# A carried attention state kept as 128x32 instead of 128x128, with keys and values prepared on VectorE

**Profiler page.** One profiled execution on the slowest core, in us unless ns is written; L12 is line 12 of the kernel. 1 busy time (PEld: TensorE's weight loads), 2 busy tenths in 40 slices (PEclk: granted clock), 3 DMA queues, 4 the chain that ended last, 5 costly groups with the idle time before them and its releaser, 6 DMA issues.

```text
span 356.8 us, 14243 instructions
## 1 busy us (share of the span) xinstructions
PE 319.1 (89%) x5230; PEld 265.9 (75%) x5230; DVE 266.8 (75%) x581; ACT 220.3 (62%) x474; POOL 244.3 (68%) x292
## 2 busy tenths in 40 slices
PE   0699998799998899999899999999999997999960
PEld 0699665566676667677678999999899996999850
DVE  4993581699998898888707999988777775777730
ACT  1445987466565564555536777656677775777740
POOL 6342182599999899999819999920077675777773
PEclk9999999999999999999969999999999999999996
DMA  8688077224435212121170111111245453444432
GB/s 223 238 290 268 1 182 206 78 61 120 123 109 134 79 47 68 51 78 52 51 239 18 32 38 37 29 29 51 56 67 73 62 68 40 68 69 61 39 31 22
DMA packets 47257, 32.01 MB, mean 90 GB/s; under 512 B 12502, under 2 KB 44886, under 8 KB 46902
## 3 DMA queue, kind: packets, MB, share of 16 engines
q1 hardware_dynamic: 39270, 23.07, 24.1%
q0 software_dynamic: 7504, 7.95, 12.7%
q10 hardware_dynamic: 432, 0.28, 0.4%
HBM read 18.10 MB, written 13.19 MB: 88 GB/s over the span
## 4 chain that ended last, share of the span: by engine, by line
PE 75%; POOL 6%; issue 4%; DMA 3%; ACT 3%; DVE 1%; SPq 1%; POOLq 0%; ACTq 0%; DVEq 0%
PE PS L1043 72%; POOL out L591 4%; POOL small L576 2%; DMA dR<-lbc_scr 1%; PE PS L1087 1%; PE PS L1228 1%; DMA lbc_scr<-C 1%; DMA elb_scr<-C 1%; POOL rows L579 0%; POOLq L127 0%; ACT Z L612 0%; ACT L648 0%; ACT F L742 0%; ACT C L732 0%; POOL x_sb L582 0%
## 5 line engine op out<-in xcount | busy, mean ns | idle before, releaser
L591 POOL DMA_INDIRECT out<-F,ids x44 | 68.3, 1552 | 48.4 <-DVE ids L980 28.6
L1043 PE MATMUL PS<-C 64*32 64x64 f32 (+3 forms) x2816 | 83.2, 265 | 6.3 <-issue 4.3
L1043 PEld LDWEIGHTS PS<-C 64*32 64x32 f32 (+3 forms) x2816 | 57.7, 118 | 29.8 <-issue 15.1
L990 DVE TENSOR_TENSOR F<-F,PS 128x512 f32<-128x512 f32 x76 | 51.5, 684 | 23.5 <-PE PS L1043 12.4
L1043 PE MATMUL PS<-C,W 128*128 128x256 f16 (+1 forms) x534 | 62.3, 273 | 3.4 <-DVE C L984 2.3
L742 ACT ACTIVATE F<-PS 128x512 f32<-128x512 f32 x76 | 45.4, 598 | 24.7 <-PE PS L1043 20.5
L1043 PEld LDWEIGHTS PS<-C,W 128*128 (+1 forms) x534 | 52.1, 99 | 10.4 <-issue 4.4
L996 DVE TENSOR_TENSOR F<-F 128x512 f16<-128x512 f32 x76 | 52.5, 706 | 4.5 <-ACT F L747 1.7
L747 ACT ACTIVATE F<-F 128x512 f16<-128x512 f32 x76 | 47.2, 629 | 12.8 <-DVE F L990 10.2
L687 ACT ACTIVATE C<-PS 128x512 f32<-128x512 f32 x64 | 38.2, 597 | 24.2 <-PE PS L1043 22.6
L1043 PE MATMUL PS<-xh,W 128*128 (+1 forms) x256 | 46.0, 278 | 0.7 <-ACT rows L718 0.4
(11 more groups left out here) (135 smaller groups left out, 555.7 us busy)
## 6 DMA issues: line engine op xcount, KB each, us to landing
F<-w SPq DMA_DIRECT2D x8, 512.0 KB
xsort<-C POOLq DMA_DIRECT2D x1, 2860.0 KB, 9.0
C<-xsort SPq DMA_DIRECT2D x22, 130.0 KB
x_sb<-x SPq DMA_DIRECT2D x8, 256.0 KB, 5.5
k_scr<-C SPq DMA_DIRECT2D x8, 256.0 KB, 3.5
C<-k_scr SPq DMA_DIRECT2D x32, 64.0 KB, 2.3
out<-x_sb SPq DMA_DIRECT2D x16, 128.0 KB, 1.8
C<-elb_scr SPq DMA_DIRECT2D x30, 64.0 KB, 2.2
```

The costliest lines, as they stand in the source:

```text
L591: pool.indirect_dma_start(out, bass.IndirectOffsetOnAxis(ap=ids[:, k:k + 1], axis=0), ysb[:, n % 2, t, :], None, compute_op=ALU.add).then_ ...
L990: dve.tensor_tensor(silu[:, half, :], silu[:, half, :], PS[:, 3 + 4 * half, :], ALU.mult).then_inc(S["f_h"], 1)
L1043: return pe.matmul(out_, lhsT, rhs, start=start, stop=stop)
```

**Old kernel.**

| what | value |
|---|---|
| median of 3 runs | 361.13 us (358.67 to 362.92) |
| the profiled execution's own time | 358.67 us |
| its span in the profile | 356.8 us |
| busy share of the span: TensorE matmul, VectorE, ScalarE, GpSimd | 89%, 75%, 62%, 68% |
| busy of the 20 us from 100 to 120 us: the same four | 18.38, 17.94, 12.08, 18.29 us |
| TensorE on the chain that ended last | 75% |
| granted TensorE clock, mean | 0.981 |

**Reference program.**

```python
def step(S, inputs):
    qb, kb, vb, lb = inputs
    o_inter = jnp.einsum('bhid,bhde->bhie', qb * jnp.exp(lb)[..., None], S)
    A = jnp.einsum('bhid,bhjd->bhij', qb, kb)
    diff = jnp.where(mask, lb[..., :, None] - lb[..., None, :], -jnp.inf)
    A = A * jnp.exp(diff)
    o_intra = jnp.einsum('bhij,bhjd->bhid', A, vb)
    tot = lb[..., -1]
    kd = kb * jnp.exp(tot[..., None, None] - lb[..., None])
    S_new = jnp.exp(tot)[..., None, None] * S + jnp.einsum('bhjd,bhje->bhde', kd, vb)
    return (S_new, o_inter + o_intra)
```

**Modification.** The state and the masked update hold, for each of the 128 key rows, only the 32 columns of their own group of four heads, 128x32 for each half chunk. The update and the readout are made by small array tiles, one for each of the four groups. The decayed keys and the spread values move from GpSimd to VectorE, at the end of the step before. VectorE takes the first half of the scores before the masked update and the second after the first recurrence; ScalarE takes the first exponential ahead of the copy of the output; TensorE takes its exponents ahead of the update, and the next chunk's ahead of scores times values. The loads of chunk 2 are issued before the store of the growth factors. All 22 block numbers are loaded by one instruction, and the routed blocks are written out without a loop.

```diff
@@ carried state
-        state = C.take([P, 2, NS, D])
-        um = C.take([P, 2, NS, D])
+        state = C.take([P, 2, NS, QR])
+        um = C.take([P, 2, NS, QR])
@@ sync: loads of a chunk
             load_keys(chunk(0, 1), 1)
+            def load_next(n):
+                b, cs = n % 2, chunk(n // 2, n % 2)
+                sp.wait_ge(S["pe_a"], n - 1)
+                load_keys(cs, b)
+                sp.wait_ge(S["pe_d"], 2 * n - 2)
+                load_exponents(cs, b)
+            load_next(2)
             sp.wait_ge(S["elb_exp"], 1)
...
-                sp.wait_ge(S["pe_a"], n - 1)
-                load_keys(cs, b)
-                sp.wait_ge(S["pe_d"], 2 * n - 2)
-                load_exponents(cs, b)
+                if n > 2:
+                    load_next(n)
@@ gpsimd
             for n in range(2, NCH):
-                if n == 3:
-                    pool.wait_ge(S["late_v"], NGRP - NEARLY)
                 spread_queries(n)
-                decayed_keys(n)
-                spread_values(n)
                 grown_queries(n - 1)
                 scatter(n - 1)
@@ scalar
+                    if has(0):
+                        decays(0)
                     if has(2):
                         act.wait_ge(S["pe_av"], n - 1)
...
-                    if has(0):
-                        decays(0)
@@ vector
+            def spread_values(n):
+                b, c = n % 2, chunk(n // 2, n % 2)
+                wait(dve, S["pe_av"], n - 1)
+                dve.tensor_copy(v_of(slice(0, P), b), v_sb[:, c, :].rearrange("p (q h e) -> p q h e", q=HQ, h=HQ)
+                                ).then_inc(S["dve_v"], 1)
+            def decayed_keys(n):
+                b, c = n % 2, chunk(n // 2, n % 2)
+                wait(dve, S["pe_u"], n - 1)
+                dve.tensor_tensor(kd[:, b, :].rearrange("p (h d) -> p h d", d=HD),
+                                  k2[:, c, :].rearrange("p (h d) -> p h d", d=HD),
+                                  sdec[:, c, :].unsqueeze(2).broadcast_to([P, H, HD]), ALU.mult
+                                  ).then_inc(S["dve_kd"], 1)
...
                     if has(0):
                         low_w(n)
-                        dve.wait_ge(S["pe_u"], n + 1)
-                        wait(dve, S["dve_s0"], n - 1)
-                        dve.tensor_tensor(um[:, b].rearrange("p s (h e) -> p s h e", e=HD),
-                                          PS[:, 5:7, P:2 * P].rearrange("p s (h e) -> p s h e", e=HD),
-                                          cc("hmask").unsqueeze(1).unsqueeze(3).broadcast_to([P, NS, H, HD]),
-                                          ALU.mult).then_inc(S["dve_um"], 1)
...
                         scores(0)
-                        scores(1)
+                        if n == 0:
+                            scores(1)
+                        dve.wait_ge(S["pe_u"], n + 1)
+                        wait(dve, S["dve_s0"], n - 1)
+                        dve.tensor_tensor(um[:, b].rearrange("p s (k e) -> p s k e", e=HD),
+                                          PS[:, 5:5 + NS, P:P + QR].rearrange("p s (k e) -> p s k e", e=HD),
+                                          cc("hsel").unsqueeze(1).unsqueeze(3).broadcast_to([P, NS, HQ, HD]),
+                                          ALU.mult).then_inc(S["dve_um"], 1)
...
                                                  um[:, b, 0, :], ALU.mult, ALU.add).then_inc(S["dve_s1"], 1)
+                        if n:
+                            scores(1)
...
+                    if 0 < n < NCH - 1:
+                        if n == 1:
+                            dve.wait_ge(S["drained"], NPIECE)
+                            dve.wait_ge(S["late_v"], NGRP - NEARLY)
+                        decayed_keys(n + 1)
+                        spread_values(n + 1)
@@ tensor: a step
-                    pe.wait_ge(S["pool_kd"], n + 1)
-                    pe.wait_ge(S["pool_v"], n + 1)
+                    pe.wait_ge(S["dve_kd"], n + 1)
+                    pe.wait_ge(S["dve_v"], n + 1)
                     wait(pe, S["act_ot"], n - 1)
-                    for s in range(NS):
-                        tok = slice(s * SUB, (s + 1) * SUB)
-                        last = mm(PS[:, 5 + s, P:2 * P].rearrange("p (q h e) -> p q h e", q=HQ, h=HQ),
-                                  kd[tok, b, :], v_of(tok, b))
+                    if known and n == 1:
+                        pe.wait_ge(S["dve_um"], 1)
+                    if not (known and n == 0):
+                        exponents(1)
+                    for q in range(HQ):
+                        rq = slice(q * QR, (q + 1) * QR)
+                        for s in range(NS):
+                            tok = slice(s * SUB, (s + 1) * SUB)
+                            last = mm(PS[rq, 5 + s, P:P + QR].rearrange("p (k e) -> p k e", e=HD),
+                                      kd[tok, b, rq], v_of(tok, b)[:, q])
                     last.then_inc(S["pe_u"], 1)
-                    exponents(1)
...
-                    pe.wait_ge(S["act_sq"], n - 1)
-                    mm(PS[:, 7, D:D + 1], squares[:, b, :], one).then_inc(S["pe_ss"], 1)
...
                     pe.wait_ge(S["pool_qd"], n)
-                    pe.wait_ge(S["dve_p"], 2 * n)
+                if has(2):
+                    pe.wait_ge(S["act_sq"], n - 1)
+                    mm(PS[:, 7, D:D + 1], squares[:, b, :], one).then_inc(S["pe_ss"], 1)
+                if has(1):
                     for s in range(NS):
                         tok = slice(s * SUB, (s + 1) * SUB)
-                        last = mm(PS[:, 5 + s, 0:SUB], state[:, u, s, :], q_dec[:, u, tok], True, False)
+                        for q in range(HQ):
+                            rq = slice(q * QR, (q + 1) * QR)
+                            last = mm(PS[rq, 5 + s, 0:SUB], state[rq, u, s, :], q_dec[rq, u, tok], True, False)
                     last.then_inc(S["pe_i"], 1)
+                if has(-1):
+                    exponents(0, ahead=1)
+                if has(1):
                     for k in range(HQ):
...
                     last.then_inc(S["pe_av"], 1)
-                if has(-1):
-                    exponents(0, ahead=1)
@@ tensor: routed blocks
-            def experts_of(n, count):
-                pe.load(block_expert[:count], expert[0:1, bass.ds(n, count)])
+            def all_experts():
+                pe.load(block_expert, expert[0:1, :])
...
-            loop(pe, (NBLK - 2) // UNROLL, routed)
+            for n in range(1, NBLK - 1):
+                routed(n)
```

More of the change, by code:

```diff
@@ L61 @@
 _at = 0
-for _name, _n in [("ident", P), ("hmask", H), ("hsel", HQ),
+for _name, _n in [("ident", P), ("hsel", HQ),
                   ("rank", P), ("ones", P), ("cum", P), ("suffix", P), ("expand", P), ("grow", P), ("cmask", CG),
@@ L98, in constants @@
     put("blk", np.arange(NBLK)[None])
-    put("hmask", head_of(k) == np.arange(H)[None])
     put("hsel", head_of(k) % HQ == np.arange(HQ)[None])
@@ L529, in grown_queries @@
                                    ).then_inc(S["pool_qd"], 1)
[L531 to L535, removed]
             def spread_queries(n):
@@ L541, in spread_queries @@
                                    cc("hsel").unsqueeze(2).broadcast_to([P, HQ, P]), ALU.mult).then_inc(S["pool_qb"], 1)
[L543 to L549, removed]
             for n in range(2):
@@ L553, in _ @@
                 spread_queries(n)
-                spread_values(n)
-            pool.wait_ge(S["sdec"], 1)
-            for n in range(2):
-                decayed_keys(n)
             grown_queries(0)
@@ L921, in late_values @@
                                   PS[:, late_bank(g), :], 1.0 / WS, None, ALU.mult).then_inc(S["late_v"], 1)
+            def spread_values(n):
[10 more added lines that the diff above has]
+                                  ).then_inc(S["dve_kd"], 1)
+            dve.wait_ge(S["blocks_zero"], 1)
+            dve.wait_ge(S["drained"], NEARLY)
+            for n in range(2):
+                spread_values(n)
+            dve.wait_ge(S["drained"], piece_of(NGRP // 2, 2) + 1)
+            dve.wait_ge(S["sdec"], 1)
+            decayed_keys(0)
+            decayed_keys(1)
             late_values(NEARLY)
@@ L1201, in step @@
                     pe.wait_ge(S["pool_qd"], n)
-                    pe.wait_ge(S["dve_p"], 2 * n)
+                if has(2):
+                    pe.wait_ge(S["act_sq"], n - 1)
+                    mm(PS[:, 7, D:D + 1], squares[:, b, :], one).then_inc(S["pe_ss"], 1)
+                if has(1):
                     for s in range(NS):
                         tok = slice(s * SUB, (s + 1) * SUB)
-                        last = mm(PS[:, 5 + s, 0:SUB], state[:, u, s, :], q_dec[:, u, tok], True, False)
+                        for q in range(HQ):
+                            rq = slice(q * QR, (q + 1) * QR)
+                            last = mm(PS[rq, 5 + s, 0:SUB], state[rq, u, s, :], q_dec[rq, u, tok], True, False)
```

(29 more changed lines are left out.)

**Forecast.** The prediction took VectorE to become the bound of attention, at about 3.35 us a step instead of 3.70: 30 x 0.35 = 10.5 us less. The sum was 361.1 - 10.5 - 2 - 2 = 346.6, say 347 us, range 338 to 356.

**Effect.** Slower: a run takes 18.6% more time than it did.

The changed kernel takes 433.13 us (median of 12 runs, 425.84 to 435.43) against 361.87 us before (12 runs): 1.186 times as long, 95% interval 1.177 to 1.194. The executions of the changed kernel differ in how long TensorE's clock stays low (mean granted clock 0.765 to 0.806), the profiled one, 432.9 us, is among the longer, and the ratio is taken from those with the higher clock.

A forecast was written before the change was run, and what follows sets the result against it.

The forecast's parts named there:

- GpSimd bounds nothing: Attention step: without decayed keys (0.47 us) and value copy (0.29 us), GpSimd's 3.4 us fall to about 2.6.
- a wait of up to 0.38 us: Attention, before the state update's weight loads: TensorE no longer waits for GpSimd's decayed keys, up to 0.38 us a step.
- an estimated 0.2 us of matmul time: Attention, state update and readout: shrinking from 128 columns to 32-column array tiles saves TensorE an estimated 0.2 us.
- the bound at 3.3 us a step: Attention: VectorE stays about 3.3 us a step and becomes the bound, a step of about 3.35 us instead of 3.70.
- 0.45 forecast: Attention step: VectorE gains the decayed keys and the value copy, an estimated 0.45 us together.
- 0.5 forecast together: Attention step: VectorE gives back part of two recurrences and of the masked copy, counted as 0.5 us.
- 2 us less at the start: Kernel start: chunk 2's keys and exponents no longer load behind the 2.29 us store of growth factors, 2 us less.
- 2 us less among the routed blocks: Routed blocks: TensorE's 2.33 us idle where block numbers are loaded again goes, 2 us less.
- The strongest way named for a slower kernel: Attention: VectorE's small operations keep nearly all their cost, 0.45 us added; 3.9 us a step, 367 us; slower overall 0.08.

**Why the prediction was wrong.**

It forecast 347 us; 433 us were measured. The main cause: relieved of keys and values, GpSimd reached its indirect write of rows right behind TensorE's readout, so that from the step at 77 us on the write started 0.25 to 0.33 us into the burst of 64 matmuls of scores times values, where before it had started 1.0 us or more ahead of it. Each such burst took 1.8 to 1.9 us from first to last start instead of 0.87 at the half clock (1.9 instead of 0.64 at the full one), with a stretch of 0.6 us without a matmul start in it, and TensorE's clock was at 0.50 for nearly all of attention. Leaving out that write brought the changed kernel from 433.1 to 379.2 us, 54 of the 71 us lost; moving it ahead of GpSimd's other operation, with all work kept, to 385.6. With the wide state put back, the write alone is the difference between 449.0 (435.9 in the fastest run) and 359.3 us and between clocks of 0.50 and 1.00. The rest of the loss, about 17 us, stays with the write away; there the tiles cost 20 us (379.2 against 359.3).

- "GpSimd bounds nothing" once it has 0.76 us less work. It is the step that failed. As a sum of busy time it was right (GpSimd busy 2.5 us a step, 39.6 us in 16 steps), but a lighter engine does its work at other times, and this one moved a DMA into another engine's burst. Nor was it work alone that was taken off. The copy of the values has to wait for the burst's end and stood ahead of the write, so it had kept the write out of that burst. With keys and values back on GpSimd and all else changed the kernel took 399.3 us and its bursts were whole.
- TensorE would lose a wait of up to 0.38 us and an estimated 0.2 us of matmul time. At the full clock the tiled update takes 0.29 us for 0.49 wide, the tiled readout 0.42 for 0.64, so 0.4 us; but the tiles also have 24 matmul instructions and as many weight loads more in each step, a term that the sum put at nothing, and in all they cost more than they gave. With the write left out of both, the changed kernel took 379.2 us with the tiles and 359.3 without. The tiles put into the kernel before took 392.3 us for 360.4, part of which goes with the write again: in 14 of 32 steps VectorE's mask started 0.66 us or more after the end of the update that it waits for, and in each of the 14 the write had started 0.2 to 0.65 us ahead of the update's last matmul.
- VectorE would become the bound at 3.3 us a step. Its work was sized well: keys and copy 0.28 + 0.23 = 0.51 us (0.45 forecast), given back 0.20 by the mask and 0.58 by the recurrences (0.72 to 0.54 and 0.65 to 0.25; 0.5 forecast together), busy 52.5 / 16 = 3.3 us. These are means of single operations, which overlap in the record, in the kernel before most of all; so they don't add up to the busy time. It bounds nothing: it was busy for 53 of 100 us.
- The full clock was taken for granted: every duration in the sum was read at 1.00. In the changed kernel with the wide update computed once more, whose clock fell from one level to the other in mid-loop, a step took 5.14 us at 2.4 GHz and 6.75 at 1.2 GHz. That is 1.6 of the 2.55 us by which the step grew (3.70 to 6.25), if it holds for the changed kernel too; the remaining 0.95 us is about what a torn burst takes longer than a whole one at the half clock, 1.9 against 0.87 us.
- 2 us less at the start and 2 us less among the routed blocks: 1.3 and 2.4 us, right in mechanism; the first is 0.7 us less than forecast. The new order itself gave nothing in attention: without tiles and write it took 119.9 us from the first to the last copy of its output, 114.9 before.
- The strongest way named for a slower kernel, VectorE's fixed costs with 367 us, is not what happened. Its 367 us is 361 us and 30 steps of 0.2 us more; the 4 us saved at the start and among the routed blocks, which the forecast counts, are left out of it.

What stays open. Why the write holds up TensorE isn't shown, only that the stretches follow it and go with it. Nor is it shown when it does: in the kernel before, a write that started 0.56 us ahead of the readout left readout and burst whole, while one that started 0.16 us ahead of the update's last matmul was followed by a mask 1.0 us late. The Trainium skill says on its page "Perfetto Trace Analysis", section "DMA Instruction — SWDGE (GPSIMD)", that the span shown for such a DMA is the making of its descriptors and not the movement of the data. The span is 1.00 us here and the stretches reach 0.3 us past its end, so descriptors and transfer are both in question; no run parts them. What brings the low clock isn't isolated either. With the wide update computed once more, eleven bursts in a row were torn at the full clock before it fell at 125 us; with the tiles alone in the kernel before it was at 0.50 from 106 to 160 us although no burst was torn.

Nor is the tiles' cost of 20 us isolated. What the profiles show of it: instructions are fetched in 35 packets, 0.57 MB, in each kernel with the wide state, and in 48, 0.79 MB, in the changed one and in the other tiled ones of the same size, and where the loop of eight steps turns back the tiled kernels have a hole of 3.8 to 4.4 us from start to start that the wide ones lack, here in the changed kernel:

```profile
152.08 0.66 PE L1058 MATMUL PS<-C 64*32 64x64 f32 x20 [0.28 <-issue]
156.36 1.16 PE L1058 MATMUL PS<-C 32*64 32x256 f32 x16 [3.62 <-issue]
```

The Trainium skill's page "Runtime: NRT & Kernel Launch", section "Instruction fetch mechanics", says that instructions come in blocks of 16 KiB and that a branch to a place no longer held waits for a fetch. The packets here are of 16 KB (0.57 MB / 35), which agrees; that the hole is such a fetch is argued, not shown.

**What to carry to other kernels.**

Work taken off an engine that is not the bound changes when all its later work starts. Before counting it as free, look up what that engine issues next, above all DMAs, and which burst of another engine it will then meet; a swap of two calls gave 47 us here, where the whole change was to give 14. Look too for the waits that go with the moved work: they may be what kept a DMA out of a burst. A burst that is torn although its engine waits for nothing is best compared with the starts of the other engines' DMAs, at a fixed distance over many steps. And a sum made from durations at the full clock holds only as long as that clock is granted: read the granted clock first, and price the fall.

**What the runs showed of the hardware.**

- TensorE's issue can be held up by GpSimd's indirect DMA (128 rows of 130 floats, 1.00 us on GpSimd): the burst of 64 small matmuls takes 0.64 to 0.78 us from first to last start in nearly all steps when the write begins 1.0 us or more ahead of it (the kernel before), 1.1 us or more when it begins 0.7 us ahead (the write moved ahead of the grown queries), and 1.92 us when it begins 0.47 us into it (the wide update added), all at 2.4 GHz.
- The write can also delay what waits for TensorE: the mask behind the update starts 1.0 us late when the write begins 0.16 us ahead of the update's last matmul, in the kernel before, and 0.66 to 1.07 us late in 14 steps of that kernel with tiles.
- A TensorE that is busy by its records does not always get the 2.4 GHz back: in the changed kernel it was busy for 92 of 100 us, with the wide update and readout back for 95.7, and the clock stayed at 0.50 in both to the end of attention. With the tiles alone, in the order of before, it was at 0.50 from 106 to 160 us and back at 1.00 by 170 us.
- Small array tiles shorten the matmuls (readout 0.64 to 0.42 us) and can still lose time: 20 us in 32 steps, 379.2 against 359.3 us, with the write left out of both kernels.
